# The q, k, v bias moved from a matmul in every tile into centred weights and a shift of one

## The diff under test

Once, after the routing and the shared experts and ahead of the experts, TensorE multiplies the q, k, v weights by a centring matrix (1 - 1/128 on the diagonal, -1/128 elsewhere) and adds the bias divided by 128 to every row of the product; ScalarE writes this back over the weights. Rows of the result sum, column by column, to the bias, so that adding one to every element of a normed row adds the bias to its product, and the centring takes away nothing of rows whose mean is zero. The one is added to `shift4` by a new last stage of VectorE for each quad. The bias matmul of each tile is dropped; the one of the output projection stays, and so does the split of the biases. The constants are made by GpSimd at the start.

```diff
+            pool.memset(centre[:], -1.0 / D)
+            pool.memset(share_row[:], 1.0 / D)
...
+            pool.affine_select(out=centre[:], in_=centre[:], compare_op=ALU.not_equal, fill=1.0 - 1.0 / D, base=0,
+                               pattern=[[-1, P]], channel_multiplier=1)
...
# scalar, ahead of run_experts(0)
+            act.wait_ge(w_centred, 1)
+            copy(attn_wT[:, 0:3, :], bank[1][:, 0:3 * D].rearrange("p (c d) -> p c d", c=3)).then_inc(w_ready, 1)
...
# tensor, project(g, t)
                 pe.matmul(o, xaT[:, (n // 4) % 2, (t % 4) * P:(t % 4 + 1) * P],
-                          attn_wT[:, 0:3, :].rearrange("p c d -> p (c d)"), start=True, stop=False)
-                pe.matmul(o, ones[0:3, :], bias3[:, 0:3 * D], start=False, stop=True).then_inc(qkv_done, 1)
+                          attn_wT[:, 0:3, :].rearrange("p c d -> p (c d)"), start=True, stop=True
+                          ).then_inc(qkv_done, 1)
...
# tensor, run_experts(q)
+                if q == 0:
+                    pe.wait_ge(w_ready, 1)
...
# tensor, called ahead of run_experts(0)
+            def centre_weights():
+
+                pe.wait_ge(consts_made, 3)
+                pe.wait_ge(gatesT_ready, GROUPS)
+                o = bank[1][:, 0:3 * D]
+                pe.matmul(o, centre[:], attn_wT[:, 0:3, :].rearrange("p c d -> p (c d)"), start=True, stop=False)
+                pe.matmul(o, share_row[:], bias_row[:, 0:3 * D], start=False, stop=True).then_inc(w_centred, 1)
...
# vector
-            QUAD_STAGES = TOPK + NORM_STAGES
+            QUAD_STAGES = TOPK + NORM_STAGES + 1
...
-            QUADS_AHEAD = QUAD_STAGES - 2
+            QUADS_AHEAD = QUAD_STAGES - 3
...
# vector, quad_stage(g, j, k)
-                if k == QUAD_STAGES - 2 and n >= 1:
+                if k == QUAD_STAGES - 3 and n >= 1:
                     dve.wait_ge(xa_ready, n)
                 if k < TOPK:
                     ins = add_choice(g, j, k)
+                elif k == QUAD_STAGES - 1:
+                    ins = dve.tensor_scalar(shift4[:], shift4[:], 1.0, None, ALU.add)
```

More of the change, by code:

```diff
@@ L142, in macaron_kernel @@
         zero_row = sb("zero_row", [P, E])
+        centre = sb("centre", [P, P])
+        share_row = sb("share_row", [1, P])
         slot_of = sb("slot_of", [P, GT, E])
@@ L199, in macaron_kernel @@
         w_transposed = sem("w_transposed")
+        w_centred = sem("w_centred")
+        w_ready = sem("w_ready")
         xn_ready = sem("xn_ready")
@@ L977, in _ @@
                 shared_rest(q)
+            centre_weights()
             run_experts(0)
```

## The computation

```
x = x + 0.5 * ffn(layernorm(x))
x = x + attn(layernorm(x))
x = x + 0.5 * ffn(layernorm(x))

ffn(x):   shared expert + top 3 of 31 experts, weighed by softmax gates, + x
attn(x):  qkv = x @ qkv_w.T + qkv_b          # 16 heads of 8
          q = relu(q) + 1e-6;  k = relu(k) + 1e-6
          kv = cumsum(k outer v);  k_cum = cumsum(k)
          out = (q . kv) / max(q . k_cum, 1e-6)
          return out @ out_w.T + out_b
```

## The kernel as it stood

| what | before |
|---|---|
| median of 3 runs | 662.95 us |
| profiled execution, its time / its span | 662.26 / 660.5 us |
| mean granted TensorE clock | 0.84 |
| PE matmul, busy | 471.0 us (71%) |
| VectorE (DVE), busy | 469.6 us (71%) |
| GpSimd (POOL), busy | 460.9 us (70%) |
| ScalarE (ACT), busy | 246.8 us (37%) |
| chain that ended last, by engine | PE 29%, POOL 26%, DVE 23%, issue 13% |

### One profiled run, no edit

How to read it: one execution, slowest core, us unless ns; L and a number is a source line. 1 busy time by engine, 2 the same in 40 slices (tenths; PEclk the granted TensorE clock), 3 DMA queues, 4 the chain that set the end, 5 groups by cost and what they waited for, 6 DMA issues and landing times.

```text
span 660.5 us, 11436 instructions
## 1 busy us (share of the span) xinstructions
PE 471.0 (71%) x2877; PEld 374.8 (57%) x2877; DVE 469.6 (71%) x1646; ACT 246.8 (37%) x713; POOL 460.9 (70%) x441
## 2 busy tenths in 40 slices
PE   3938705993899698897757889974599479988000
PEld 3636605993898355464634456563599479976000
DVE  6893934664588499999899999978667246723951
ACT  3404202763476533142423143341266446733000
POOL 3067777777777647686777668874677777777773
PEclk9985866998799698899659898975699879999555
DMA  6999215994798300000110000012299479831331
GB/s 185 305 308 290 69 48 161 271 262 132 213 274 235 94 8 23 20 27 22 48 49 20 20 25 25 29 45 79 84 266 264 149 196 270 249 108 52 111 98 50
DMA packets 125872, 85.62 MB, mean 130 GB/s; under 512 B 10270, under 2 KB 117186, under 8 KB 125826
## 3 DMA queue, kind: packets, MB, share of 16 engines
q1 hardware_dynamic: 71938, 39.45, 20.4%
q0 software_dynamic: 12288, 25.19, 13.4%
q10 hardware_dynamic: 41600, 20.45, 11.1%
HBM read 39.70 MB, written 45.35 MB: 129 GB/s over the span
## 4 chain that ended last, share of the span: by engine, by line
PE 29%; POOL 26%; DVE 23%; issue 13%; DVEq 4%; ACT 2%; DMA 2%; POOLq 0%; ACTq 0%; SPq 0%
POOL y_tok L475 14%; POOL xs_rows L462 9%; PE bank L911 6%; PE bank L889 6%; PE bank L876 5%; DVE x L1273 3%; POOL w_ring L488 3%; PE bank L869 3%; DVE hot_slots L1351 3%; DVEq L1223 2%; DVE num_den L1355 2%; PE bank L726 2%; DVE xsT L1239 1%; DVE top_id L1130 1%; DVE group_stats L1017 1%
## 5 line engine op out<-in xcount | busy, mean ns | idle before, releaser
L462 POOL DMA_INDIRECT xs_rows<-xn,slots x192 | 196.5, 1023 | 97.7 <-issue 55.2
L475 POOL DMA_INDIRECT y_tok<-ys_rows,slots x192 | 189.5, 987 | 56.5 <-issue 54.6
L628 ACT ACTIVATE hT<-bank,w_ring 128x128 f32<-128x128 f32 x312 | 91.8, 365 | 129.8 <-PE bank L889 125.1
L1233 DVE COPY w_ring<-experts 128x257 f32 x312 | 83.8, 310 | 35.8 <-issue 19.2
L889 PE MATMUL bank<-xsT,w_ring 128*128 128x128 f32 x624 | 94.3, 290 | 13.4 <-DVE xsT L1239 13.3
L1239 DVE COPY xsT<-bank 128x384 f32<-128x384 f32 x104 | 57.3, 551 | 61.1 <-PE bank L869 60.8
L488 POOL TENSOR_TENSOR w_ring<-qk,v_aug 128x1152 f32<-128x1152 f32 x32 | 69.5, 2172 | 36.1 <-DVE hot_slots L1351 27.5
L889 PEld LDWEIGHTS bank<-xsT,w_ring 128*128 128x128 f32 x624 | 83.1, 203 | 18.4 <-DVE xsT L1239 18.2
L876 PE MATMUL bank<-w_ring,hT 128*128 128x128 f32 x624 | 89.1, 280 | 1.2 <-ACT hT L628 1.2
L869 PE MATMUL bank<-ident,xs_in 128*128 128x128 f32 x312 | 54.7, 289 | 46.2 <-DMA xs_in<-xs_rows 33.9
L911 PE MATMUL bank<-w_ring,tri 128*128 128x360 f32 (+1 forms) x192 | 74.9, 530 | 10.9 <-POOL w_ring L488 10.6
(11 more groups left out here) (155 smaller groups left out, 687.7 us busy)
## 6 DMA issues: line engine op xcount, KB each, us to landing
xs_in<-xs_rows SPq DMA_DIRECT2D x104, 192.0 KB
ys_rows<-ys_out ACTq DMA_DIRECT2D x104, 192.0 KB
xs_rows<-ys_out SPq DMA_DIRECT2D x2, 4992.0 KB, 26.1
xs_rows<-xn,slots POOLq DMA_INDIRECT x192, 2.3
y_tok<-ys_rows,slots POOLq DMA_INDIRECT x192, 2.5
out_dram<-x SPq DMA_DIRECT2D x7, 256.0 KB, 2.4
x<-in_L_attn_x_dram SPq DMA_DIRECT2D x2, 512.0 KB, 4.6
out_dram<-x SPq DMA_DIRECT2D x4, 64.0 KB, 1.6
```

Source lines behind the costliest of these rows:

```text
L462: pool.indirect_dma_start(xs_rows[g], bass.IndirectOffsetOnAxis(slots[:, n, k:k + 1], 0), xn[:, n, :], None).then_inc(xs_scattered[g], 16)
L475: pool.indirect_dma_start(y_tok[:, g * GT + t, k, :], None, ys_rows[g], bass.IndirectOffsetOnAxis(slots[:, g * GT + t, k:k + 1], 0)).then_ ...
L628: ins = act.activation(hT[:, C % 2, u * P:(u + 1) * P], bank[2 + C % 2][:, u * P:(u + 1) * P], ACT.Gelu, bias=w_ring[:, C % RING, u, 2 * F ...
L1233: ins = dve.tensor_copy(w_ring[:, C % RING, u:u + 1, :], experts[:, bass.ds(e, 1), :])
```

## Timing with the edit

New time over old: 0.9961, so close to no change.

The changed kernel takes 660.74 us (median of 6 runs, 659.82 to 661.33) against 662.86 us for the kernel before (661.25 to 663.57). The ratio is 0.9961, 95% interval 0.9945 to 0.9977: some 2 us less.

A forecast was written before the change was run, and what follows sets the result against it. It took the attention chain through TensorE, VectorE and GpSimd as the bound, VectorE fullest and leading in each stage's last third. 3.5 us off less 1.0 us added gave 2.5 us off: 660.4 us, between 657.0 and 663.3.

The forecast's parts named there:

- The bias matmul on the chain: Attention stages, TensorE: of 32 removed bias matmuls twelve lie on the chain at 0.26 to 0.44 us, 3.5 us off together.
- The added stage of VectorE: Attention stages: one new VectorE stage in each of eight quads, 1.3 us in all, perhaps 1 us on the path.
- The centring: Ahead of the experts: two matmuls and a copy, done once while TensorE and ScalarE stand idle, cost nothing.
- The gain handed on whole: Behind the attention: all of the 2.5 us off is passed on to the routing and scatters that follow.
- The way to the other side: Attention: VectorE already sets the pace, nothing gained, new stages cost 1.3 us, 664.3 us; slower by over 0.2% given 0.12.

## Review

### Why the prediction was right about the time and wrong about its source

The forecast was 660.4 us, between 657.0 and 663.3, faster; 660.74 us was measured, 0.39% less than before (0.23 to 0.55). The time, the range and the direction held. The reasons did not, in both terms of the sum (3.5 us off for the bias matmuls, 1.0 us on for the new VectorE stages) and in what became of the gain between the stages. That the time came out near is luck.

**Main cause.** The tiles of the attention became faster because TensorE's granted clock no longer fell in them, not by the time of the removed matmuls: four falls, some 2.4 us together, did not come in the changed kernel. In the trace of the kernel before, the clock fell from 2.4 to 1.2 GHz in four places of the two attention stages, behind two waits of TensorE close together (1.32 us for VectorE's state and 1.80 for GpSimd's outer product in the first of them); the six sums that followed took 3.09 to 3.64 us instead of 2.20, and TensorE needed two tiles to catch up. In the changed kernel it fell in none of these places. The time from tile 4 to tile 8 in each stage, between the starts of VectorE's attention output, from the traces:

| kernel | bias matmuls per tile | first stage | second stage |
|---|---|---|---|
| before | 1 | 23.24, clock fell | 23.34, clock fell |
| changed | 0 | 22.62 | 22.60 |
| changed, matmul put back | 1 | 23.27, clock fell | 22.67 |
| changed, two matmuls | 2 | 22.61 | 22.66 |
| before, two matmuls | 2 | 23.54, clock fell | 22.68 |
| before, TensorE's waits filled | 1 | 22.57 | 22.60 |

Where the clock held, none, one and two bias matmuls give the same within 0.11 us; where it fell, it is 0.6 to 0.9 us more. Four falls are some 2.4 us: tiles 1 to 11 took 58.74 and 58.40 us in the kernel before, 57.50 and 57.24 with its waits filled.

The falls were not only taken away. The changed kernel lost the clock in two other places, of which one cost nothing that is seen (tile 13 of the first stage) and one 1.8 us (the head of the second stage, 6.30 us from tile 0 to tile 1 instead of 4.48). In the two profiled executions 1.51 us were gained between the first attention output and the last (202.91 and 201.40 us). By an estimate from these numbers 0.6 us of it is what the clock gave in all, 2.4 less 1.8; the rest lies at the heads of the stages and between them.

The times of whole kernels agree in part. With two bias matmuls in each tile of the changed kernel the clock held at the head of the second stage too, and it took 660.59 us (ratio 0.9965), as fast as with none; with one put back it fell again in the two places of the first stage and the kernel took 662.28 us (0.9997). The kernel before took 661.75 us (0.9977, 0.9958 to 0.9995) once 40 matmuls of constants in its waits held the clock in the four places, all bias matmuls in place, though its clock now fell at the head of the second stage instead; the changed kernel with the same filling took 661.77. Executions of the kernel before, without any edit, go the same way: of 35 on one chip the 11 with a mean granted clock of 0.845 or more had a median of 661.61 us and the 16 with 0.841 or less 664.05; on two other chips it was 661.35 and 663.73, and 663.27 and 664.15. The six of the changed kernel had a median clock of 0.846. That is a correlation and does not show which causes which.

Not settled is how much of the 2 us is the clock alone: the light filling of the kernel before gave 0.23% of the 0.39%, and the intervals overlap. A heavier filling held the clock in both kernels, at the head of the second stage too, and left them 3.3 us apart (661.9 and 658.58), with intervals that do not meet. The traces explain 1.4 of it, half of that as a cost of the filling, so a gain of the removed matmuls apart from the clock is not excluded.

The Trainium skill, "TensorE: Matmul & The Clock Gate", section "HAM oscillation — how this bites in real kernels", tells of a kernel in which waits let the clock fall anew in each tile of a loop, so that the price is paid every time; the trace before agrees in part, with falls 23.75 us apart (sums at 250.81 and 274.56 us) in a loop whose quads take 23, but in two quads of each stage only.

**The bias matmul on the chain, forecast at 3.5 us.** This step failed. The chain of waits did pass the matmul in twelve tiles at 0.26 us and more, but eight of the twelve lay in the two tiles behind the slow sums, where TensorE was late and ran without a gap. They were on the chain because the clock had fallen; with the clock held the same matmuls cost nothing in these tiles. Of the other four, at the heads of the stages, the traces bear out 0.2 to 0.4 us at one place: from tile 1 to tile 2 of the first stage it took 7.79 us in the kernel before with its waits filled, 7.61 in the changed kernel with the same filling and 7.43 in the changed kernel without the added stage. In the second stage it took 7.92 us with and without the matmul under that filling. The next tile of the first stage was 0.3 us faster in the changed kernel too (6.34 us instead of 6.65), but not through the matmul: with it put back it took 6.36. There one VectorE instruction (the mean of a quad's rows) took 0.49 us in the kernel before and 0.18 in the changed one; why stays open.

**The added stage of VectorE, forecast at 1.0 us.** This failed too: with the stage left out the changed kernel took 660.81 us, and the quads 22.57 and 22.60 us against 22.62 and 22.60 with it. VectorE is busy 19.25 of 20 us there, and 0.17 us per quad still found room. The two misses point opposite ways, and the clock gave what the matmuls were to give, which is why the sum came out near.

**The centring, forecast at nothing.** Right: two matmuls and a copy between 83.8 and 86.0 us, almost 20 us before TensorE's next work.

**The gain handed on whole.** Through the routing and scatters behind a stage it was: in the profiled executions the lead was 0.98 us at the last attention output and 0.9 at the end of the span. It was lost ahead of that: 2.19 us at the head of the second attention stage shrank to 0.18, because the clock fell in the waits there and six sums took 4.21 us instead of 2.20. Eight matmuls over three rows, put into the first of these waits, did not hold it (4.18 us, 660.95 us in all). Where it did hold, with matmuls of 128 rows in both waits and in others, the changed kernel took 658.58 us.

**The way to the other side**, VectorE setting the pace wherever TensorE seems to, was the truer picture of the tiles. It did not make the kernel slower, since the new stages cost nothing and the clock was not in it.

### What to carry to other kernels

A piece on the chain of waits is worth its time only if the engine is late for that reason: look for what made the engine late, and whether the same instructions take longer there than elsewhere (here 3.64 against 2.20 us). When TensorE waits for others in a loop, read the granted clock stretch by stretch before pricing its work; taking matmuls away, doubling them or filling its waits may each change the time through the clock alone. If doubling a piece of work does not make the kernel slower (ratio 0.9995 here, in the kernel before), it is not bound by that work. And a fall that is avoided in one place can come in another, so look at the whole stage, not only at the place that was filled.

### What the hardware showed unexpectedly

The same wait does and does not let the clock fall: behind 1.34 us it had fallen and behind 1.33 us it had not, in one execution, and behind 1.87 us it held four times in the changed kernel and fell once, at 251.72 us, when eight small matmuls had been added to it in a later wait. So the length of the last wait alone doesn't decide; what does stays open. A fall need not cost anything either: 3.90 us for six sums instead of 2.20 in tile 13 of the first stage left VectorE's times from tile 12 on as they were. The kernel before scattered from 659.99 to 665.73 us over 29 runs on one chip. The Trainium skill, "TensorE: Matmul & The Clock Gate", section "What's actually happening", says that the share of clock pulses passed depends on how busy the engine has recently been, and that the number of slow matmuls varies from run to run. The runs agree with the second: the mean granted clock of the six executions of the changed kernel went from 0.841 to 0.850. They agree with the first in that 40 matmuls put into TensorE's waits, 1.05 and 1.50 us of them around the first place, held the clock in the four places where the kernel before had lost it; but 1.47 us of smaller matmuls in one wait at the head of the second stage did not hold it there.
